# The last output quarter of the last group, summed head by head in spare banks

## The edit

Both versions compute the same products. In the new one the last quarter of Wo for the last group (set 31, units 124 to 127) is no longer summed tile by tile in the ring. Its token tiles 0, 1 and 2 have the banks `pj_a`, `pj_b` and `stat`, and tile 3 has a ring bank, whose place in the order is in slot 130. `part_o(j)` adds unit 124+j to all four tiles, 12 matmuls: j=0 in slot 130 ahead of the attention of unit 126, j=1 in slot 131 ahead of the attention of unit 127, j=2 at the start of slot 132. `make_o` then adds unit 127 alone to each tile, three matmuls. The transpositions `x2` 0 and 1 come one tile later in the order than before.

```diff
--- before.py
+++ after.py
@@ -77,8 +79,10 @@
 END_TILES = {
     0: ([("v", -1, 3, 0), ("v", -1, 3, 1)], [("v", -1, 3, 2), ("v", -1, 3, 3)]),
     1: ([("o", -1, 2, 0), ("o", -1, 2, 1)], []),
-    2: ([("o", -1, 2, 2), ("o", -1, 2, 3)], []),
-    4: ([("o", -1, 3, 0), ("o", -1, 3, 1), ("x2", -1, None, 0), ("o", -1, 3, 2), ("x2", -1, None, 1), ("o", -1, 3, 3)],
+    2: ([("o", -1, 2, 2), ("o", -1, 2, 3)], [("op", -1, 3, 0)]),
+    3: ([], [("op", -1, 3, 1)]),
+    4: ([("op", -1, 3, 2), ("o", -1, 3, 0), ("o", -1, 3, 1), ("o", -1, 3, 2), ("x2", -1, None, 0), ("o", -1, 3, 3),
+         ("x2", -1, None, 1)],
         [("xa", -1, None, 0), ("h", -1, None, 0), ("x2", -1, None, 2), ("h", -1, None, 1), ("x2", -1, None, 3),
          ("small", -1, None, 0), ("xa", -1, None, 1), ("quant", -1, None, 0), ("quant", -1, None, 1), ("h", -1, None, 2),
          ("xqt", -1, None, 0), ("h", -1, None, 3), ("f", -1, None, 0), ("xqt", -1, None, 1), ("small", -1, None, 1),
@@ -202,7 +206,7 @@
         TAB_LOADS, LATE_LOADS = 4 + 4 + 1, 1 + 1 + 2
         SETUP_DVE, LATE_GAMMA, LATE_TERN = 15, 9, 23
 
-        names = """tab_in turned c_first0 c_first1 c_first2 c_first3 late_in dense_in subj_in wb_in gamma_out w2_out setup_pool setup_dve setup_act late_dve
+        names = """end_made end_taken tab_in turned c_first0 c_first1 c_first2 c_first3 late_in dense_in subj_in wb_in gamma_out w2_out setup_pool setup_dve setup_act late_dve
             x_in cond_in raw_in0 raw_in1 raw_in2 raw_in3 raw_in4 keep_out keep_in0 keep_in1 rows_in out_done
             saved_q saved_k saved_g saved_v saved_o wq_in wk_in wg_in wv_in wo_in
             w_hi_done w_split ring_mm0 ring_mm1 ring_mm2 ring_mm3 ring_free0 ring_free1 ring_free2 ring_free3
@@ -229,23 +233,40 @@
             return [(kind, (g + d) * SETS + s if s is not None else g + d, t)
                     for kind, d, s, t in tiles if 0 <= g + d < GROUPS]
 
+        LAST_O = GROUPS * SETS - 1
+        end_banks = (pj_a, pj_b, stat)
+
+        def in_ring(tile):
+            kind, n, t = tile
+            return kind not in NO_BANK and not (kind == "op" and t) and (kind, n) != ("o", LAST_O)
+
         ring_order = [("cond", 0, t) for t in range(HT)]
         for U in range(SLOTS):
-            ring_order += [t for at in range(2) for t in tiles_at(U, at) if t[0] not in NO_BANK]
+            ring_order += [("o", LAST_O, HT - 1) if t[0] == "op" else t
+                           for at in range(2) for t in tiles_at(U, at) if in_ring(t)]
             if 0 <= U - 4 < UNITS:
                 ring_order.append(("pv", U - 4, 0))
         ring_no = {t: n for n, t in enumerate(ring_order)}
 
+        def at_end(kind, n, t):
+            return (kind, n) == ("o", LAST_O) and t < HT - 1
+
         def ring_bank(kind, n, t):
+            if at_end(kind, n, t):
+                return end_banks[t]
             return ring[ring_no[kind, n, t] % TILE_RING]
 
         def made(kind, n, t=0):
 
+            if at_end(kind, n, t):
+                return S["end_made"], t + 1
             no = ring_no[kind, n, t]
             return S[f"ring_mm{no % TILE_RING}"], no // TILE_RING + 1
 
         def taken(kind, n, t=0):
 
+            if at_end(kind, n, t):
+                return S["end_taken"], t + 1
             no = ring_no[kind, n, t]
             return S[f"ring_free{no % TILE_RING}"], no // TILE_RING + 1
 
@@ -1198,11 +1219,14 @@
                                                 for k in range(KC)]).then_inc(made_sem("v", s, t), 1)
 
             def make_o(s, t):
-                wo = w_big["v" if s == GROUPS * SETS - 1 else "o"]
+                if s == LAST_O:
+                    if t == 0:
+                        pe.wait_ge(S["oglo"], SET * s + SET)
+                    last_heads(t, SET - 1).then_inc(made_sem("o", s, t), 1)
+                    return
+                wo = w_big["o"]
                 if t == 0:
-                    if s == GROUPS * SETS - 1:
-                        pe.wait_ge(S["wv_in"], 64 * (GROUPS - 1) * SETS + 64)
-                    elif s < SETS:
+                    if s < SETS:
                         pe.wait_ge(S["w_split"], split_no["o", s * SET + 3] + 1)
                     else:
                         pe.wait_ge(S["wo_in"], wo_loads("o", s))
@@ -1212,6 +1236,25 @@
                 three(ring_bank("o", s, t)[:], [(og_hi[:, (SET * s + j) % OG_RING, cols], og_lo[:, (SET * s + j) % OG_RING, cols],
                                                  wo[:, 0, j, :], wo[:, 1, j, :]) for j in range(SET)]
                       ).then_inc(made_sem("o", s, t), 1)
+
+            def last_heads(t, j):
+
+                wo, cols = w_big["v"], slice(t * P, (t + 1) * P)
+                u = SET * LAST_O + j
+                return three(ring_bank("o", LAST_O, t)[:], [(og_hi[:, u % OG_RING, cols], og_lo[:, u % OG_RING, cols],
+                                                             wo[:, 0, j, :], wo[:, 1, j, :])],
+                             start=j == 0, stop=j == SET - 1)
+
+            def part_o(j):
+                if j == 0:
+                    pe.wait_ge(S["wv_in"], 64 * (GROUPS - 1) * SETS + 64)
+                    pe.wait_ge(S["gated"], UNITS)
+                    pe.wait_ge(S["tap_k"], 3 * UNITS)
+                    pe.wait_ge(S["rr"], UNITS // 2)
+                    free_bank("o", LAST_O, HT - 1)
+                pe.wait_ge(S["oglo"], SET * LAST_O + j + 1)
+                for t in range(HT):
+                    last_heads(t, j)
 
             def turn_x2(g, t):
                 pe.wait_ge(*taken("o", SETS * g + SETS - 1, t))
@@ -1295,6 +1338,8 @@
                         make_beta_columns(n)
                     elif kind == "v":
                         make_v(n, t)
+                    elif kind == "op":
+                        part_o(t)
                     elif kind == "o":
                         make_o(n, t)
                     elif kind == "x2":
```

## The computation

```python
x = x + attn(cond(x, subjects, weights), ...)      # x: 64 rows x 64 tokens x 512
x = x + ffn(cond2(x, W, A, Bm, scalings, adapters), weight, bias)

def cond(x, subjects, w):  return einsum('bct,bcd->bdt', x, w[subjects])
def attn(h, ...):          # 16 heads of 128
    q, k, v, gate = h @ Wq, h @ Wk, h @ Wv, silu(h @ Wg)
    beta = sigmoid(h @ Wb + bb)
    q, k = layernorm(silu(causal_dwconv(q))), layernorm(silu(causal_dwconv(k)))
    S = (1 - beta_t) S + beta_t v_t k_t^T;  o_t = S q_t      # scan over 64 tokens
    return (o * gate) @ Wo                                   # 2048 -> 512
def cond2(x, ...):         return x @ W.T + s * (x @ A_b.T) @ B_b.T     # rank 16, chosen per row
def ffn(x, weight, bias):  # rms norm, 8-bit rounded rows, ternary weights
    return (x_q @ w_ternary.T) * gamma * x_scale + bias
```

## Where the time went without the edit

| what | value |
|---|---|
| median time of 3 runs | 2485.77 us (2485.18 to 2485.89) |
| the profiled execution: its time, its span | 2486.88 us, 2485.1 us |
| TensorE busy over the span | 2397.0 us, 96% |
| VectorE, ScalarE, GpSimd busy | 67%, 43%, 33% |
| last head: gating (VectorE), high part (ScalarE), low part (GpSimd) | 0.69, 0.63, 1.26 us |
| addition of one output tile to `acc` (VectorE) | 0.69 us |
| high part, low part of a transposed tile (`x_hi` ScalarE, `x_lo` VectorE) | 0.60, 0.69 us |

### One profiled run, no edit

One profiled execution on the slowest core, in us unless ns is written; L12 is line 12 of the kernel. 1 busy time (PEld: TensorE's weight loads), 2 busy tenths in 40 slices (PEclk: granted clock), 3 DMA queues, 4 the chain that ended last, 5 costly groups with the idle time before them and its releaser, 6 DMA issues. The chain is left out here.

```text
span 2485.1 us, 36012 instructions
## 1 busy us (share of the span) xinstructions
PE 2397.0 (96%) x13268; PEld 1837.6 (74%) x13268; DVE 1656.6 (67%) x2653; ACT 1073.3 (43%) x1615; POOL 817.4 (33%) x637
## 2 busy tenths in 40 slices
PE   6789999999999999999999999999999999999986
PEld 5567777777777777777777777777777777777765
DVE  4656666776667666676666766667666776667763
ACT  4545544443444444453444443443443543444431
POOL 3466543232233223323133232333133222333330
PEclk9999999999999999999999999999999999999997
DMA  6788867566666666668566585656766566666650
GB/s 219 244 311 296 292 227 262 185 233 220 219 227 217 228 217 227 201 201 278 184 225 228 179 279 188 226 203 207 260 219 233 191 236 213 220 231 208 227 195 17
DMA packets 290088, 551.21 MB, mean 222 GB/s; under 512 B 94259, under 2 KB 118875, under 8 KB 289915
## 3 DMA queue, kind: packets, MB, share of 16 engines
q1 hardware_dynamic: 235714, 353.55, 42.4%
q10 hardware_dynamic: 54200, 195.36, 23.3%
HBM read 495.08 MB, written 53.74 MB: 221 GB/s over the span
## 5 line engine op out<-in xcount | busy, mean ns | idle before, releaser
L552 POOL TENSOR_TENSOR og_lo<-gt,og_hi 128x512 fp32r<-128x512 f32 x128 | 179.2, 1400 | 1136.8 <-ACT og_hi L1071 1136.8
L830 DVE SCALAR_TENSOR_TENSOR y_q<-pj_a,conv,y_q 128x504 f32<-128x504 f32 (+2 forms) x384 | 281.1, 732 | 125.8 <-ACT y_q L1048 116.2
L1147 PE MATMUL pj_a<-ht_hi,wg 128*128 128x512 f32 x1024 | 356.3, 409 | 5.8 <-DVE y_q L830 5.5
L1147 PE MATMUL pj_a<-ht_hi,wq 128*128 128x512 f32 x1024 | 348.9, 402 | 8.0 <-issue 4.0
L1147 PE MATMUL pj_b<-ht_hi,wk 128*128 128x512 f32 x1024 | 344.5, 397 | 0.0
L1147 PE MATMUL ring<-wv,ht_hi 128*128 128x512 f32 x1024 | 319.6, 393 | 0.5 <-POOL wv L542 0.5
L548 POOL TENSOR_TENSOR y_k<-y_k,sq_both 128x512 f32<-128x512 f32 x128 | 205.2, 1609 | 342.2 <-DMA sq_both<-m_rows 342.0
L830 DVE SCALAR_TENSOR_TENSOR y_k<-pj_b,conv,y_k 128x504 f32<-128x504 f32 (+2 forms) x384 | 281.4, 733 | 52.3 <-ACT y_k L1048 43.2
L1147 PE MATMUL ring<-wo,og_hi 128*128 128x512 f32 x992 | 312.5, 396 | 0.0
L1147 PEld LDWEIGHTS pj_b<-ht_hi,wk 128*128 128x128 f32 x1024 | 192.1, 188 | 91.8 <-issue 49.5
L1147 PEld LDWEIGHTS pj_a<-ht_hi,wg 128*128 128x128 f32 x1024 | 195.5, 191 | 53.4 <-issue 4.0
(11 more groups left out here) (194 smaller groups left out, 4150.1 us busy)
## 6 DMA issues: line engine op xcount, KB each, us to landing
wq<-parts_q ACTq DMA_DIRECT2D x112, 512.0 KB, 3.7
wk<-parts_k ACTq DMA_DIRECT2D x112, 512.0 KB, 5.5
wg<-parts_g ACTq DMA_DIRECT2D x112, 512.0 KB, 6.5
wv<-parts_v SPq DMA_DIRECT2D x112, 512.0 KB, 8.9
sq_both<-m_rows SPq DMA_DIRECT2D x110, 512.0 KB, 5.9
sq_both<-r_rows SPq DMA_DIRECT2D x110, 512.0 KB, 5.2
wo<-parts_o SPq DMA_DIRECT2D x108, 512.0 KB, 8.7
keep<-keep_rows SPq DMA_DIRECT2D x256, 64.0 KB, 6.0
```

Of the source, the lines that this page charges most:

```text
L552: G.tensor_tensor(og_lo[:, u % OG_RING, :], gt[:, u % GT_RING, :], og_hi[:, u % OG_RING, :].bitcast(F32), ALU.subtract).then_inc(S["oglo"], 1)
L830: V.scalar_tensor_tensor(out=yy[:, :, k:], in0=pp[:, :, :L - k], scalar=conv[:, i, h, 3 - k:4 - k], in1=yy[:, :, k:], op0=ALU.mult, op1=AL ...
L1147: last = T.matmul(psum, a, b, start=start and n == 0 and m == 0, stop=stop and n == len(pairs) - 1 and m == 2)
```

## On the chip

Run time stayed within half a per cent, down by 0.16%.

| | median | runs | range |
|---|---|---|---|
| before | 2486.15 us | 22 | 2483.46 to 2491.91 |
| changed | 2482.92 us | 22 | 2477.49 to 2487.22 |

The ratio is 0.9984, with a 95% interval of 0.9978 to 0.9990: 4.0 us faster, between 2.5 and 5.5. The profiled execution of the changed kernel took 2478.91 us, with a span of 2477.1 us.

What follows compares the result with a forecast made beforehand. Bound by TensorE over the whole span, but in the last 75 us alternating between it and short VectorE, ScalarE and GpSimd chains. 4.5 us gained less 1 to 2 for a lower clock: 2482.6 us, range 2479.8 to 2485.4.

Steps and rivals of the forecast that it cites:

- bank wait: Ahead of the adapter: second transposition waits for the fourth output tile's accumulation, whose bank it reuses; adapter's first matmul at about 2433.3.
- delayed attentions: Last two heads: a pass of about 2.77 us ahead of each delays head 126's attention by 1.8 us, head 127's by 2.9.
- hidden third pass: Behind the last attention: 12 matmuls, about 2.77 us, hide wholly behind the unchanged chain gate, high part, low part.
- gain up to the adapter: From the last heads to the adapter's first matmul: about 2433.3 against 2437.83, a gain of 4.5 us, matmuls counted fast.
- clock behind the new gap: Adapter and dense matmuls, behind a new gap of about 3 us: a lower clock loses 1 to 2 us of the gain.
- feared case: Clock low in the first two passes, delaying both attentions up to 5 us more, and in dense tiles: 2488 us; no separate chance.

## Afterwards

### Why the prediction was right

The prediction was 3.2 us faster, between 0.4 and 6.0; measured are 4.0 us by the ratio (2.5 to 5.5), and 3.2 by the medians (2486.15 and 2482.92 us). That the medians meet the forecast to a tenth is luck: the forecast is 4.5 us gained up to the adapter less 1.3 for the clock behind it, and the traces show 4.2 to 4.8 less 0.6 on the mean.

**Main cause.** Of the 48 output matmuls that stood behind the low part of the last head, 36 now run earlier, while the last heads are still being attended, gated and split: three passes of 12, one ahead of the attention of each of the last two heads (units 126 and 127) and one behind it. What that moves is the first adapter matmul, the point from which both versions do the same: it comes 18.72 us behind the score product of unit 126 (the q by k product of the last head but one, the last instruction that both versions have at the same place), in both traces of the changed kernel, against 22.93 and 23.56 in the two of the kernel before. From that product to the end of the span the changed kernel took 64.90 and 66.13 us, the kernel before 70.20 and 69.59. The account of the 4.21 us between the first traces, by what each run changed:

| term | us | from |
|---|---|---|
| TensorE keeps its full clock in the output matmuls | -1.81 | before with one spare pass in the gap: 22.93 to 21.12 |
| both attentions wait behind a pass | +2.72 | before with three spare passes, none taken away: 21.12 to 23.84 |
| 36 matmuls off the path, at 2.77 for 12 | -8.31 | three times the 2.77 us that 12 output matmuls took in the chain of waits |
| waits for the transpositions in front of the adapter | +3.2 | what is left to the 18.72 measured; 1.52 of it is the bank wait, shown below |

So, in these traces, the schedule is worth 2.4 us (21.12 to 18.72) and the clock 1.8, or 2.4 when the second trace of the kernel before is taken; the clock's part could have been had with work that is thrown away. The clock's part alone was also timed: with 12 unread matmuls in the gap and all else as before, the kernel took 0.9990 of the time (0.9981 to 1.0000). That interval overlaps the change's (0.9978 to 0.9990), so the split rests on the offsets, of one trace for the kernel with the unread matmuls, and not on the times. With all three passes added as unread work and nothing taken away it took 1.0001 (0.9991 to 1.0010), and its adapter started at 23.84, 5.12 us later than in the change, so filling the idle time is not what made the change faster as a whole: it is that 36 matmuls left the end.

**The delayed attentions: right.** The first pass was to delay the attention of unit 126 by 1.8 us and the second that of unit 127 by 2.9. Measured are 1.82 (1.65 to 3.47) and 2.79 (5.15 to 7.94).

**The hidden third pass: right.** It was to run wholly within the time in which the last head is gated and its high and low part are made. Its last matmul ended at 2423.93 us of the span, and the last 12 matmuls started at 2424.01, when the low part was ready (2422.67 and 1.29).

**The bank wait: right, and shown.** The second transposition was to wait for the addition of output tile 3, whose bank it reuses. With that transposition in another bank, and the order unchanged, the adapter started 1.52 us earlier (17.20 against 18.72), and the kernel took 0.9971 of the time of before (0.9958 to 0.9983). Of the other 1.7 us in the table, 1.41 are the wait for the low part of the second transposed tile, whose splitting the output matmuls used to cover; that is read from the timeline of PE, and no run took it away. The remaining 0.3 us match the slower start of the last 12 matmuls out of a wait: their first three took 0.96 us in the chain of waits, where with all passes behind the last attention, and so no wait, they took 0.68. In the kernel with the other bank 1.48 us of waiting are left, and there the addition of output tile 3 on VectorE stands ahead of the low part, so the addition still costs something without the bank.

**The gain up to the adapter: 4.5 expected, 4.21 and 4.84 measured.** The first is against the first trace of the kernel before, the second against the other. The sum counted the output matmuls at full clock without saying what share of the gain that is. It is 1.81 of 4.21, or 2.44 of 4.84, so nearly half of what looked like a gain by schedule was one by the clock.

**The clock behind the new gap: wrong as a certain loss.** The prediction expected 1 to 2 us to be lost in the adapter and dense tiles, behind the new wait of TensorE ahead of the adapter. In the first trace of the changed kernel nothing was lost there, the granted clock being 1.00 up to the third dense tile; in the second, 1.23 us were (first dense matmul at 21.89 and 23.12), with the same schedule to 0.01 us. The feared case, a low clock already in the two early passes, came in neither trace: the 12 matmuls of each took 2.94 and 2.97 us in the chain of waits of the first trace, near the 2.77 of full clock, the granted clock from 2411.3 to 2421.3 us was 1.00, and in the second trace the attentions stand at the same offsets. The loss behind the new wait is one that some executions have and others don't, and the two traces put it at 0.6 us on the mean, where 1 to 2 had been expected and 1.3 taken off. The Trainium skill, "TensorE: Matmul & The Clock Gate", section "Part 1: The HAM clock gate (the "warmup" mystery)", says that the clock has two levels, that the low one is the default and activity releases it, and that the point at which it is released varies from run to run with the phase of a free-running window. The traces agree in so far as two executions of one schedule had the clock low at different instructions; that the phase is the reason here no run shows.

**Which pass earns what.** The prediction gave each pass its delay but not its worth. With all three behind the last attention, none ahead of one, the kernel has the same ratio as the change (0.9984 both), and the adapter starts at 19.61. The two early passes take about 5.5 us of matmuls off the place behind the last attention (24 at 2.77 for 12), pay 2.8 for the later attention, 1.5 for the bank wait that their place in the ring order brings and 0.3 for the slower start of the last 12, and leave 0.9. With the other bank for the second transposition they leave 2.4 (19.61 to 17.20). Each of these is read from single traces; the ratios of the three kernels do not differ beyond their intervals.

### What to carry to other kernels

Work pulled into a gap of an in-order engine costs the part that exceeds the gap, and this delays whatever stands behind it, instructions that another engine waits for too. That alone is no reason to put it behind them: here two passes of 2.77 us into gaps of 0.97 and 1.73 delayed the last attention by 2.8 us, but left 5.5 us less to do behind it, and all three passes behind it started the adapter 0.9 us later. Count all gaps, and fill each as far as it goes. When partial sums are parked in a ring of banks, look who takes that bank next; here the reuse cost 1.5 us of the 8.3 that were moved. Before a gain is put down to the schedule, run the schedule before with spare work in the gap: it separates what the clock gives (here 1.8 us, or 2.4 against the other trace) from what the order gives (2.4).

### What the runs showed of the hardware

- A gap of 2.83 us on TensorE, with idle times of 0.97 and 1.73 us shortly before it, left the clock at 0.52 and 0.50 for the matmuls behind it in both traces of the kernel before: 24 matmuls took 7.50 and 8.18 us instead of 5.71. 12 unread matmuls in the gap kept it at 1.00.
- A low stretch at the third dense tile is in every trace, behind an idle time of 2.2 us, the 12 adapter matmuls and an idle time of 2.3 to 3.2 us. What it costs changes by more than 1 us: the tile took 4.88 to 5.15 us in six executions, and 6.25 and 6.32 in two. Those two are of different kernels, the changed one with another bank and the one before, and the second trace of the one before had 5.13, so it is no property of a schedule.
- One schedule can keep or lose the full clock behind a wait: with 1.40 us idle, a transposition of 0.63 and 1.41 us idle ahead of them, the 12 adapter matmuls took 1.68 us in one execution of the changed kernel (granted clock 1.00) and 2.90 in the other (0.62).
- The score product of unit 126 came between 2412.16 and 2415.51 us in the eight traces, though all kernels do the same up to there. A spread of 3.35 us arises upstream, nearly as large as the effect of 4.0, so only offsets inside the tail could be read to tenths.
